# Reordering the attention turn of a fused adaLN block: scatters of rows spread over two slots, first bf16 parts one slot later, row maxima stored and loaded ahead of the later key parts

## The chip, the cores and the metric

The kernel runs on one core of one Trainium2 chip. The metric is device time in microseconds (us) of the whole program; lower is better.

## The reference, cut to what matters

Input is 32 batch rows of 256 tokens by 128 features. Each goes through an adaLN block: a gated linear attention, and then a feed-forward block which is itself an attention and a mixture of experts.

```python
h = _layernorm(x, axis=-1) * (1 + ca) + sa
x = x + ga * gla(h, ...)                         # gated linear attention
h = _layernorm(x, axis=-1) * (1 + cb) + sb
x = x + gb * ffn(h, ...)
# inside ffn, for h of one batch row:
x = h + mla_attention(rmsnorm(h, norm1_w), ...)  # 16 heads of 8, latent of 64, rotary q and k, causal softmax
x = x + moe(rmsnorm(x, norm2_w), ...)            # 4 experts, argmax gate, hidden 512
```

The change touches only the middle stage: `mla_attention` of all 32 batch rows and the sorting of tokens by expert.

## The kernel before, in words

The program has three stages: the linear attention, then the **attention turns** of `feed_forward`, then the experts' tiles and the output. In the attention stage each of the five engines (TensorE, VectorE, ScalarE, GpSimd and the DMA queue of SyncE) runs its own `body(i, on_)` for turn numbers `i` from -4 to 34. The loop in `turns` holds turns 6 to 26 (three turns per pass, 21 in all); the others are written out one by one, and in them only the steps run whose batch exists. Every engine takes its instructions strictly in the order written, and semaphores with names such as `rt_ready` tie them together.

A turn is a software pipeline over eight batches. Step names give the batch that a step works on: `NORM` = i+4 (layernorm, scale and shift), `PROJ` = i+3 (latent, q and k projections, rotary), `STACK` = i+2 (k's parts and the load of the stacked q and k), `MAXI` = i+1 (scores for the row maxima), `PROB` = i and `LATE` = i-1 (scores again, exponentials, values), `TAIL` = i-2 (output projection, rmsnorm, gate) and `ROUTE` = i-3 (place of each token in the list of its expert). A turn has eight slots, `j` = 0 to 7, and each step stands in a fixed slot of each engine.

The steps that the change and the prediction touch:

- **Parts.** Rotated q and k are float32, and are split in three bf16 parts. GpSimd adds the two rotary halves (`rotated`, tile `rt`, L1058); ScalarE copies it to bf16, the first part (`part`, L1150, `p0_ready`); VectorE subtracts (`rest_of`, L1302, tile `rr`); ScalarE copies that, the second part (`p1_ready`); VectorE subtracts again (`last_part`, L1349, `parts_ready`). The DMA queue stores each to `parts_dram` (`part_store`, L936), two or three copies or one, and later loads the stack of 48 rows to `qs` and `ks` (L970, L972). x=0 is q (PROJ, slots 4 to 6), x=1 is k (STACK, slots 0 to 2 of the next turn).
- **Maxima.** VectorE reduces 12 banks of scores to `nm` (L1278). GpSimd's `largest_in_parts` splits them in bf16 parts `nparts` (L1045 to L1051, slot 7). TensorE transposes them (L1637, slot 1), ScalarE copies them out as `nT` (L1184), the queue stores them to `negmax_dram` (L951) and loads them back as three rows of `qs` (L959). The first scores of PROB in slot 4 (L1534) wait for that load (`negmax_in`).
- **Masks.** GpSimd's `keys_after_queries` zeroes the upper triangle of each tile of exponentials (L1036, one or two per slot, eight per turn).
- **Rows.** VectorE's `place_rows` finds the row of each token (L1329 to L1342, slot 1). GpSimd scatters the 256 normed tokens `a2` with two indirect DMAs (L1105, slot 6).
- **Reciprocal roots.** `rstd` on GpSimd, two instructions (L1026 and L1029), serves four norms: `ln_rs` (slot 1), `la_rs` (slot 3), `s2r` (slot 4), `s1r` (slot 5).
- **Chains.** In slot 5 VectorE scales `a` by `s2r` (L1389) and TensorE transposes it (L1521) before the scores of slot 6 (L1534) and the k projection (L1674). In slot 7 VectorE picks the expert (`choose`, L1307 to L1321), rotates k (`rotate`, L1295) and normalises (`normalised`, L1286 and L1289, `on_ready`); at the start of the next turn TensorE's L1610 waits for that, and behind it stand the scores of all of slot 0.

Of the kernel before, what the change touches and what calls it, by code (L numbers as in the profile page):

```python
# [19 lines left out]
TB = T // P  # L20
# [697 lines left out]
def feed_forward(nc, out, x_res, ident, mhalf, rowmod_dram, constants):  # L718
# [21 lines left out]
    with ExitStack() as ctx:  # L740
# [175 lines left out]
        def _(sp):  # L916
# [22 lines left out]
            def body(i, on_):  # L939
                if on_(NORM):  # L940
# [3 lines left out]
                      .then_inc(mod_in, 16)  # L944
                if on_(STACK):
                    part_store(i + STACK, 1, 0)
                if on_(PROB):
# [4 lines left out]
                if on_(STACK):  # L952
                    part_store(i + STACK, 1, 1)
                    part_store(i + STACK, 1, 2)
                if on_(PROB):
# [4 lines left out]
                                 maxima.rearrange("o a h t -> (o a) (h t)")).then_inc(negmax_in, 16)  # L960
                if on_(STACK):
                    s = i + STACK
                    sp.wait_ge(parts_out[0], 48 * (s.n + 1))
                    wait(sp, "prob_mm", s + -3)
                    if isinstance(s.n, int) and s.n == 0:
                        sp.wait_ge(zeros_set, 6)
                    sin = stack_in[s.par]
                    qd, kd = (x[:, :, :].rearrange("r h t -> r (h t)") for x in (qs[s.par], ks[s.par]))
                    sp.dma_start(qd[KROWS:KROWS + MROWS, :], qd[P - MROWS:P, :]).then_inc(sin, 16)
                    sp.dma_start(qd[0:KROWS, :], parts_dram[bass.ds(s.n, 1), 0].rearrange("o r h t -> (o r) (h t)"))                      .then_inc(sin, 16)  # L970
                    sp.wait_ge(parts_out[1], 48 * (s.n + 1))
                    sp.dma_start(kd[0:KROWS, :], parts_dram[bass.ds(s.n, 1), 1].rearrange("o r h t -> (o r) (h t)"))                      .then_inc(sin, 16)  # L972
# [43 lines left out]
        def _(pool):  # L1016
# [43 lines left out]
            def body(i, on_):  # L1060
                for j in range(SLOTS):
                    lag, p = probability_step(j)
                    if j == 0 and on_(STACK):
                        rotated(i + STACK, 1)
# [28 lines left out]
                    if j == 5 and on_(NORM):  # L1093
                        s = i + NORM
                        rstd(s, s1[:, :], s1e, s1r, EPS_RMS, 1.0 / D, "f_sq", "f_eps2", "f_rstd2", "a1_ready")
                    if j == 7 and on_(MAXI):
                        largest_in_parts(i + MAXI)
                    if j == 6 and on_(ROUTE):

# [3 lines left out]
                        apart(pool)  # L1103
                        for t in range(TB):
                            pool.indirect_dma_start(rows_dram[:, :], bass.IndirectOffsetOnAxis(row_at[:, t:t + 1], 0),  # L1105
                                                    a2[s.par][:, t, :], None).then_inc(rows_out, 16)
# [19 lines left out]
        def _(act):  # L1126
# [38 lines left out]
            def body(i, on_):  # L1165
                for j in range(SLOTS):
# [7 lines left out]
                    if j == 0 and on_(TAIL):  # L1174
                        s = i + TAIL
                        copied(s, "onTp", ("wo_mm", s + -1), onT[:, :], PS[:, MB, T:2 * T], "onT_ready")
                    if j == 0 and on_(STACK):
                        part(i + STACK, 1, 0, rt, "rt_ready", "p0_ready")
                    if j == 1 and on_(PROB):
# [6 lines left out]
                    if j == 1 and on_(STACK):  # L1186
                        part(i + STACK, 1, 1, rr, "rr1_ready", "p1_ready")
                    if j == 2 and on_(LATE):
                        values_out(i + LATE, 0)
                    if j == 3 and on_(TAIL):  # L1190
                        squares(i + TAIL, "r_ready", "t_eps", sqk, s2, "t_sq")
                    if j == 4 and on_(NORM):
                        squares(i + NORM, "h_ready2", "f_eps2", sqj, s1, "f_sq")
                    if j == 4 and on_(PROJ):
                        part(i + PROJ, 0, 0, rt, "rt_ready", "p0_ready")
                    if j == 5 and on_(PROJ):
# [4 lines left out]
                                       bias=lnb[:, 0:1]).then_inc(S["laT_ready"], 1)  # L1201
                        part(s, 0, 1, rr, "rr1_ready", "p1_ready")
                    if j == 6 and on_(TAIL):
                        s = i + TAIL
                        copied(s, "a2Tp", ("lg_mm", s + -1), a2T[:, :], PS[:, MB, T:2 * T], "a2T_ready")
                    if j == 6 and on_(LATE):
                        values_out(i + LATE, 1)
                    if j == 7 and on_(NORM):
                        s = i + NORM
# [37 lines left out]
        def _(dve):  # L1247
# [104 lines left out]
            def body(i, on_):  # L1352
                for j in range(SLOTS):
                    lat = PS[:, MB, 0:TB * LAT].rearrange("p (t c) -> p t c", t=TB)
                    if j == 1 and on_(STACK):
                        rest_of(i + STACK, 1)
                    if j == 2 and on_(STACK):
                        last_part(i + STACK, 1)
# [36 lines left out]
                    if j == 3 and on_(PROJ):  # L1395
                        rotate(i + PROJ, 0, "q_mm")
                    if j == 5 and on_(PROJ):
                        rest_of(i + PROJ, 0)
                    if j == 6 and on_(PROJ):
                        last_part(i + PROJ, 0)  # L1400
                    if j == 7 and on_(TAIL):
                        choose(i + TAIL)
                    if j == 7 and on_(PROJ):
                        rotate(i + PROJ, 1, "k_mm")
                    if j == 7 and on_(LATE):
# [393 lines left out]
```

## Time and profile before

| | us |
|---|---|
| median of 3 runs | 1375.21 |
| lowest and highest run | 1372.72, 1375.29 |
| the profiled execution | 1373.22 |
| its span in the profile | 1371.0 |
| busy: TensorE, VectorE, ScalarE, GpSimd | 1076.1, 969.5, 642.8, 658.1 |
| mean granted TensorE clock | 0.937 of full |
| turns of the loop (21) | 427.0 |

The span is the time from the first to the last instruction on the chip. The time of a run holds 2.2 us more than the span of the same execution. No engine is busy all of the time: the stage of turns is held by waits between engines that each take instructions in order, so the totals alone don't say what bounds it.

### The profile page before, as it was taken

How to read it: one execution, taken by the hardware profiler on the slowest of the kernel's cores; microseconds unless marked ns; L12 is line 12 of the kernel's file. 1: busy time of each engine (PE TensorE's matmuls, PEld its weight loads, DVE VectorE, ACT ScalarE, POOL GpSimd, SP SyncE). 2: the span in 40 equal slices, each digit the busy share in tenths (PEclk: the TensorE clock that was granted, in tenths of full speed). 3: DMA queues.
4: the chain of work that ended last, by engine and by line, in shares of the span. 5: the costliest groups of instructions: out<-in, count | busy, mean ns of one | idle time of the engine just before them, and what ended most of it. 6: DMA issues, size and time to landing. Idle time of an engine off the chain costs nothing.

```text
span 1371.0 us, 34018 instructions
## 1 busy us (share of the span) xinstructions
PE 1076.1 (78%) x9664; PEld 770.8 (56%) x9664; DVE 969.5 (71%) x2464; ACT 642.8 (47%) x1553; POOL 658.1 (48%) x1056
## 2 busy tenths in 40 slices
PE   3778888888875378888888888888888873999950
PEld 1456455454644246565566656666566552999950
DVE  2858788777874478887887877887887733555547
ACT  2433444545341236566565656656556551444420
POOL 0522222122222547677677777777676553344420
PEclk9889999999997589999999999999999995999985
DMA  7100000000000354434434434434443401221138
GB/s 215 37 5 5 8 4 8 4 8 4 4 8 4 74 113 105 94 90 101 93 91 95 102 85 92 104 89 92 99 96 87 82 11 30 56 57 54 57 89 245
DMA packets 112770, 92.43 MB, mean 67 GB/s; under 512 B 12739, under 2 KB 104547, under 8 KB 109318
## 3 DMA queue, kind: packets, MB, share of 16 engines
q1 hardware_dynamic: 108358, 82.75, 25.6%
q0 software_dynamic: 4352, 8.96, 2.0%
q8 instruction: 28, 0.46, 0.1%
q14 instruction: 32, 0.26, 0.1%
HBM read 51.44 MB, written 39.44 MB: 66 GB/s over the span
## 4 chain that ended last, share of the span: by engine, by line
PE 18%; issue 14%; POOL 12%; DVE 8%; DMA 7%; ACT 6%; SPq 1%; POOLq 1%; ACTq 1%; DVEq 0%
PE PS L1745 5%; PE PS L1732 5%; ACT pexp L1138 4%; DMA qs<-negmax_dram 3%; POOL rt L1058 3%; POOL rows_dram L1105 2%; POOL pexp L1036 2%; PE PS L1742 1%; DVE nm L1278 1%; ACT parts L1150 1%; PE PS L1534 1%; DMA rt<-rowmod_dram 1%; DMA o_sb<-y_dram 1%; PE PS L1557 1%; PE PS L1521 1%
## 5 line engine op out<-in xcount | busy, mean ns | idle before, releaser
L1278 DVE TENSOR_REDUCE nm<-PS 128x2 f32<-128x512 f32 (+1 forms) x384 | 255.6, 684 | 76.5 <-PE PS L1574 43.4
L1138 ACT ACTIVATE pexp<-PS 128x512 f32<-128x512 f32 x384 | 214.0, 592 | 115.5 <-PE PS L1534 71.6
L1036 POOL TENSOR_SCALAR_AFFINE_SELECT pexp<-pexp 128x512 f32<-128x512 f32 x256 | 164.0, 641 | 111.3 <-ACT pexp L1138 110.4
L1121 POOL DMA_INDIRECT y_dram<-rt,to x68 | 66.7, 980 | 103.4 <-ACT rt L1237 80.5
L1557 PE MATMUL PS<-pexp,v 128*32 128x256 f32 (+1 forms) x2048 | 110.4, 333 | 1.3 <-ACT o_sb L1144 0.9
L1582 PE MATMUL PS<-ks,qs 128*128 128x256 bf16 x512 | 99.4, 277 | 0.0
L1534 PE MATMUL PS<-qs,ks 128*128 128x256 bf16 x512 | 83.0, 278 | 12.3 <-DMA qs<-negmax_dram 11.0
L1577 PE MATMUL PS<-above_sb,ident_b 128*128 128x256 bf16 x256 | 71.7, 280 | 23.8 <-DVE nm L1278 20.7
L221 POOL TENSOR_SCALAR ln_ve<-ln_mv 128x4 f32<-128x4 f32 x16 | 3.7, 230 | 168.5 <-DVE ln_mv L367 168.5
L564 PE MATMUL PS<-qg_bd,kg 128*128 128x512 f32 x128 | 59.1, 604 | 26.9 <-DVE sg L429 25.1
L1557 PEld LDWEIGHTS PS<-pexp,v 128*32 128x32 f32 x2048 | 53.8, 109 | 45.3 <-issue 19.2
L1745 PE MATMUL PS<-pexp 128*128 128x128 f32 x544 | 76.7, 285 | 0.0
L1105 POOL DMA_INDIRECT rows_dram<-a,row_at x64 | 65.0, 1015 | 23.1 <-issue 19.8
L1732 PE MATMUL PS<-o_sb,pexp 128*128 128x128 f32 x544 | 75.2, 281 | 0.0
L237 POOL TENSOR_TENSOR x_res<-x_res,yg 128x512 f32 (+1 forms) x16 | 20.3, 1266 | 108.8 <-DVE yg L403 108.8
L1150 ACT ACTIVATE parts<-rt 128x256 bf16<-128x256 f32 x64 | 26.7, 416 | 97.6 <-POOL rt L1058 97.5
L1242 ACT ACTIVATE pexp<-PS 128x512 f32<-128x512 f32 x68 | 40.6, 597 | 59.6 <-PE PS L1745 45.3
L550 PE MATMUL PS<-wvg,hT 128*128 128x512 f32 x128 | 60.8, 619 | 9.7 <-DVE og L472 9.7
L1475 DVE COPY pexp<-w 128x512 f32 x68 | 32.7, 481 | 49.8 <-PE PS L1745 34.2
L1745 PEld LDWEIGHTS PS<-pexp 128*128 128x128 f32 x544 | 67.3, 195 | 0.0
L1732 PEld LDWEIGHTS PS<-o_sb,pexp 128*128 128x128 f32 x544 | 66.1, 192 | 0.4
L319 ACT ACTIVATE sq<-PS 128x1024 f32<-128x1024 f32 x16 | 16.4, 1025 | 103.9 <-PE PS L593 103.9
(235 smaller groups left out, 2901.4 us busy)
## 6 DMA issues: line engine op xcount, KB each, us to landing
parts_dram<-parts SPq DMA_DIRECT2D x64, 192.0 KB, 2.1
qs<-parts_dram SPq DMA_DIRECT2D x32, 384.0 KB
ks<-parts_dram SPq DMA_DIRECT2D x32, 384.0 KB
parts_dram<-parts SPq DMA_DIRECT2D x64, 128.0 KB, 1.8
pexp<-rows_dram SPq DMA_DIRECT2D x68, 64.5 KB, 1.8
mod_bc<-rowmod_dram SPq DMA_DIRECT2D x32, 128.0 KB
parts_dram<-parts SPq DMA_DIRECT2D x64, 64.0 KB, 1.5
o_sb<-y_dram SPq DMA_DIRECT2D x16, 256.0 KB, 3.8
```

The costliest lines, as they stand in the source:

```text
L550: pe.matmul(PS[:, 4 + j, :], hT[:, j * P:(j + 1) * P], wvg[:, :], start=True, stop=True)\
L1036: pool.affine_select(out=buf, in_=buf, compare_op=ALU.is_ge, fill=0.0, base=0, pattern=[[0, 4], [1, P]], channel_multiplier=-1).then_inc(S ...
L1105: pool.indirect_dma_start(rows_dram[:, :], bass.IndirectOffsetOnAxis(row_at[:, t:t + 1], 0), a2[s.par][:, t, :], None).then_inc(rows_out, 16)
L1121: pool.indirect_dma_start(y_dram[:, :], bass.IndirectOffsetOnAxis(to[n.c % 4][:, 0:1], 0), ys[n.c % 4][:, :], None).then_inc(y_out[n.c % 4 ...
L1138: act.activation(pexp[:, hg % 2, x * 512:(x + 1) * 512], PS[:, PB[g % 2], :], ACT.Exp, scale=float(MD) ** -0.5).then_inc(S["prob_ready"], 1)
L1278: dve.tensor_reduce(to, PS[:, XB[g % 2], :].rearrange("p (h k) -> p h k", h=heads), AX.X, ALU.max, negate=True)\
L1534: mm = pe.matmul(bank[:, c * T:(c + 1) * T], k[:, 4 * hg + 2 * x + c, 0:P], q[:, 4 * hg + 2 * x + c, :], start=True, stop=True)
L1557: mm = pe.matmul(PS[32 * c:32 * c + 32, OB, o], v1[s.par][:, kt, rd, e, c, :], pexp[:, hg % 2, pr], start=(kt == 0 and e == 0), stop=(kt = ...
L1577: pe.matmul(bank.rearrange("p (h k) -> p h k", h=2)[:, :, P:2 * P], ident_b[:, :], above[:, :].unsqueeze(1).broadcast_to([P, 2, P]), start ...
L1582: mm = pe.matmul(bank[:, c * T:(c + 1) * T], q[:, h, P:2 * P], k[:, h, :], start=False, stop=True, skip_group_check=True)
L1732: mm = pe.matmul(bank, hidT[n.par][:, m, :], w2_now[n.par][:, m, :], start=False, stop=(m == HT - 1))
L1745: mm = pe.matmul(PS[:, HB[n.par], m * P:(m + 1) * P], w1_now[n.par][:, m * P:(m + 1) * P], xsT[n.par][:, :], start=False, stop=True, skip_ ...
```

## The change

Five moves, none of which removes or adds an instruction:

1. **DMA queue.** The order was: k's first part, maxima out, k's second and third part, maxima in, stack. It is now: maxima out, k's first part, maxima in, k's second and third part, stack.
2. **GpSimd.** The two scatters of L1105 stood together at the end of slot 6. One now stands at the end of slot 3 and one at the end of slot 5. The splitting of the maxima stands at the head of slot 7, ahead of the masks.
3. **ScalarE.** Each copy to bf16 stands one slot later: k's first from slot 0 to slot 1 and second from 1 to 2, q's first from slot 4 to slot 5 (behind `laT`) and second from 5 to 6.
4. **VectorE, k.** `rest_of` moves from slot 1 to slot 2 and `last_part` from slot 2 to slot 3.
5. **VectorE, q.** `rest_of` moves from slot 5 to slot 6, and `last_part` from slot 6 to slot 7. In slot 7 the order was choose, rotate k, normalise; it is now rotate k, last part, choose, normalise.

```diff
 # DMA queue
-                if on_(STACK):
-                    part_store(i + STACK, 1, 0)
                 if on_(PROB):
                     s = i + PROB
                     wait(sp, "nT_ready", s)
                     maxima = negmax_dram[bass.ds(s.n, 1)]
                     sp.dma_start(maxima.rearrange("o a h t -> (o a h) t"), nT[:, :]).then_inc(negmax_out, 16)
                 if on_(STACK):
-                    part_store(i + STACK, 1, 1)
-                    part_store(i + STACK, 1, 2)
+                    part_store(i + STACK, 1, 0)
...
                                  maxima.rearrange("o a h t -> (o a) (h t)")).then_inc(negmax_in, 16)
                 if on_(STACK):
+                    part_store(i + STACK, 1, 1)
+                    part_store(i + STACK, 1, 2)
 # GpSimd
                 for j in range(SLOTS):
                     lag, p = probability_step(j)
+                    if j == 7 and on_(MAXI):
+                        largest_in_parts(i + MAXI)
...
-                    if j == 7 and on_(MAXI):
-                        largest_in_parts(i + MAXI)
-                    if j == 6 and on_(ROUTE):
+                    if j in (3, 5) and on_(ROUTE):
...
-                        for t in range(TB):
+                        for t in (j // 2 - 1,):
 # ScalarE
-                    if j == 0 and on_(STACK):
-                        part(i + STACK, 1, 0, rt, "rt_ready", "p0_ready")
...
                     if j == 1 and on_(STACK):
-                        part(i + STACK, 1, 1, rr, "rr1_ready", "p1_ready")
+                        part(i + STACK, 1, 0, rt, "rt_ready", "p0_ready")
                     if j == 2 and on_(LATE):
                         values_out(i + LATE, 0)
+                    if j == 2 and on_(STACK):
+                        part(i + STACK, 1, 1, rr, "rr1_ready", "p1_ready")
...
-                    if j == 4 and on_(PROJ):
-                        part(i + PROJ, 0, 0, rt, "rt_ready", "p0_ready")
...
-                        part(s, 0, 1, rr, "rr1_ready", "p1_ready")
+                        part(s, 0, 0, rt, "rt_ready", "p0_ready")
...
+                    if j == 6 and on_(PROJ):
+                        part(i + PROJ, 0, 1, rr, "rr1_ready", "p1_ready")
 # VectorE
-                    if j == 1 and on_(STACK):
+                    if j == 2 and on_(STACK):
                         rest_of(i + STACK, 1)
-                    if j == 2 and on_(STACK):
+                    if j == 3 and on_(STACK):
                         last_part(i + STACK, 1)
...
-                    if j == 5 and on_(PROJ):
+                    if j == 6 and on_(PROJ):
                         rest_of(i + PROJ, 0)
-                    if j == 6 and on_(PROJ):
+                    if j == 7 and on_(PROJ):
+                        rotate(i + PROJ, 1, "k_mm")
                         last_part(i + PROJ, 0)
                     if j == 7 and on_(TAIL):
                         choose(i + TAIL)
-                    if j == 7 and on_(PROJ):
-                        rotate(i + PROJ, 1, "k_mm")
```

## Rows read from the trace of the kernel before

**Rows 1.** Stretches: length, busy us per engine, granted clock, DMA share, GB/s.
```profile
441.00:608.70 167.70, 119.90 (x1085) 82.61 (x1085) 122.20 (x319) 80.63 (x235) 104.80 (x187) 0.86 0.43 94
608.70:1035.70 427.00, 366.66 (x3823) 257.45 (x3823) 342.81 (x945) 257.57 (x736) 306.23 (x568) 1.00 0.41 94
1035.70:1147.00 111.30, 86.51 (x918) 60.06 (x918) 64.95 (x192) 56.52 (x154) 63.05 (x115) 0.91 0.23 52
```

**Rows 2.** Instructions in order of time, TensorE: start, length, idle before it.
```profile
873.87 0.17 PE L1610 MATMUL PS<-pick,before_sb 128*128 128x8 bf16 x1 [0.79 <-DVE on L1289]
...
893.74 0.17 PE L1610 MATMUL PS<-pick,before_sb 128*128 128x8 bf16 x1 [0.78 <-DVE on L1289]
...
934.45 0.17 PE L1610 MATMUL PS<-pick,before_sb 128*128 128x8 bf16 x1 [0.78 <-DVE on L1289]
```

**Rows 3.** Waits of the 21 loop turns: total us, times, longest.
```profile
ACT parts L1150 <- POOL rt L1058: 66.4, 42, 2.2
PE PS L1610 <- DVE on L1289: 17.3, 22, 0.8
DVE a L1389 <- POOL s2r L1029: 11.2, 20, 1.0
DVE rr L1302 <- ACT parts L1150: 9.2, 21, 0.8
PE PS L1674 <- ACT v L1222: 7.9, 21, 0.4
PE PS L1534 <- DMA qs<-negmax_dram: 7.8, 16, 0.8
```

**Rows 4.** The turn from 873.87, in order of time, GpSimd.
```profile
881.67 0.74 POOL L1077 TENSOR_TENSOR r_res<-xc,mod_bc 128x256 f32 x1 [0.19 <-POOL xc L1074]
...
883.42 0.71 POOL L1029 TENSOR_TENSOR la_rs<-la_ve,mhalf 128x2 f32<-128x2 f32 x1 [0.15 <-POOL la_ve L1026]
884.44 0.64 POOL L1036 TENSOR_SCALAR_AFFINE_SELECT pexp<-pexp 128x512 f32<-128x512 f32 x1 [0.31 <-ACT pexp L1138]
```

**Rows 5.** Groups of GpSimd's instructions, loop turns: busy, mean ns, idle before.
```profile
L1105 POOL DMA_INDIRECT rows_dram<-a,row_at x42 | 42.5, 1013 | 12.6 <-issue 12.6
```

**Rows 6.** The turn from 873.87, in order of time, VectorE.
```profile
876.69 0.43 DVE L1302 TENSOR_TENSOR rr<-rt,parts 128x256 f32<-128x256 f32 x1 [0.29 <-ACT parts L1150]
...
886.24 0.94 DVE L1389 TENSOR_SCALAR a<-r_res,s2r 128x128 f32 x2 [0.28 <-POOL s2r L1029]
...
889.34 0.42 DVE L1349 TENSOR_TENSOR parts<-rr,parts 128x256 bf16<-128x256 f32 x1
890.54 0.69 DVE L1278 TENSOR_REDUCE nm<-PS 128x2 f32<-128x512 f32 x1 [0.79 <-PE PS L1582]
...
891.56 0.17 DVE L1312 TENSOR_TENSOR hit<-lg,lmax 128x8 f32<-128x8 f32 x1
```

**Rows 7.** The same turn, in order of time, TensorE.
```profile
887.33 0.41 PE L1521 MATMUL PS<-ident_sb,a 128*128 128x128 f32 x2
887.58 0.79 PE L1534 MATMUL PS<-qs,ks 128*128 128x256 bf16 x4
...
889.05 0.70 PE L1674 MATMUL PS<-laT,wuk 128*128 128x256 f32 x2 [0.35 <-ACT v L1222]
```

**Rows 8.** In order of time before the loop, VectorE and GpSimd.
```profile
545.43 0.58 DVE L1312 TENSOR_TENSOR hit<-lg,lmax 128x8 f32<-128x8 f32 x1
...
545.35 0.64 POOL L1036 TENSOR_SCALAR_AFFINE_SELECT pexp<-pexp 128x512 f32<-128x512 f32 x1 [0.67 <-ACT pexp L1138]
```

**Rows 9.** One stretch of the loop, columns as in rows 1.
```profile
741.50:743.50 2.00, 2.00 (x12) 1.64 (x10) 1.28 (x3) 1.62 (x6) 0.70 (x2) 0.50 1.06 180
```

**Rows 10.** In order of time, turns outside the loop, VectorE and TensorE.
```profile
470.04 0.43 DVE L1302 TENSOR_TENSOR rr<-rt,parts 128x256 f32<-128x256 f32 x1 [1.28 <-ACT parts L1150]
...
1082.55 0.61 PE L1534 MATMUL PS<-qs,ks 128*128 128x256 bf16 x4 [1.54 <-DMA qs<-negmax_dram]
...
1110.44 0.27 PE L1637 MATMUL PS<-ident_b,nparts 128*48 128x128 bf16 x2 [1.73 <-POOL nparts L1051]
```

## The prediction

> **What bounds the kernel now.** I read the table of stretches first, to see how large the stage is that the change touches. The attention turns take 706 us of the 1371: 168 written-out turns at the start, 427 in the loop, 111 at the end [rows 1]. In the loop TensorE is busy 86%, VectorE 80%, GpSimd 72%, ScalarE 60%: nobody is full, so the length of a turn is that of a chain through several in-order engines. Next the instructions in order of time give that length. L1610 starts once per turn: the stretch of the loop was cut from its first start to its last, so 21 turns take 427.0 us [rows 1], 20.33 each, but they are not alike. The turn from 873.87 takes 19.87, and the two from 893.74 take 40.71, of which the second has the loop's jump in it and about 20.84 [rows 2]. So every third turn costs 1 us extra.
>
> The waits name what the change aims at: ScalarE waits 66.4 us for GpSimd's `rt` before a first part, VectorE 9.2 us for that part, TensorE 7.8 us for the load of the maxima [rows 3]. The chain of waits shows what closes the circle: at the end of a turn TensorE waits 0.8 for VectorE's `on` every time; `on` follows the last reduction of the maxima; that follows the k projection and, before it, the transposes of `a`; `a` follows `s2r` on GpSimd; and `s2r` stands behind `la_rs` and one mask [rows 2, 4, 6, 7]. The large wait of ScalarE hangs on the same GpSimd queue. GpSimd is off the bound by its busy share and on it by its order in slots 2 to 4.
>
> **The change part by part, in the turn from 873.87** (19.87 us, no jump in it).
>
> *K's parts on VectorE.* `rest_of` waited 0.29 for ScalarE [rows 6]; a slot later the first part has long been there, so the 0.29 goes, and over the loop at most 9.2/21 = 0.44 per turn [rows 3]. Both subtractions still stand before the statistics of the latent, so only the wait is saved there, and TensorE's own pace gives back about half of it: I take 0.13. Against it, `last_part` now starts about 7.7 us into the turn, beside GpSimd's `r_res` at 7.80 to 8.54 (881.67 less 873.87) [rows 4], which itself comes up to 0.5 sooner; before, it lay beside an idle GpSimd. A VectorE instruction with operands in SBUF that started 0.08 after a GpSimd mask took 0.58 [rows 8] where that operation takes 0.17 without one [rows 6]. Price of the overlap: 0 to 0.3. Net for `la_rs`: between 0.13 earlier and 0.17 later; I take 0.05 earlier.
>
> The Trainium skill says the same of the mechanism (SBUF — State Buffer, "Who interferes with whom"): a VectorE instruction with two SBUF inputs contends with a GpSimd instruction that reads SBUF, and whoever comes second waits. By that rule the loss is the larger end, and the turn comes out about 0.1 longer than by my middle; the row agrees that such a pair collides.
>
> *First scatter in slot 3.* It stands directly between `la_rs` and the mask, that is, on the chain. One costs GpSimd 1.01 and 0.30 of issue ahead of it, 1.31 [rows 5]. Its cover is the 0.31 that the mask waited for exponentials [rows 4]. So the mask, `s2r`, `rt` and VectorE's `a` come 1.00 later. VectorE had waited 0.28 for `s2r` already [rows 6], so no slack is left there.
>
> *What ScalarE gives back.* ScalarE's q part no longer blocks the third exponentials of PROB, so TensorE's scores of slot 6 don't stall in the middle (0.79 where four such matmuls take 0.61) and `v` is copied sooner, which ends the wait of 0.35 [rows 7]. These two are 0.53; the pipelining they broke is worth up to 0.16 more. I take 0.6. The k projection and all behind it are then 1.00 - 0.6 = 0.4 later, 0.35 with the 0.05 above.
>
> *Slot 7.* Q's `last_part` moves from a place where VectorE then idled 0.79 for TensorE to one ahead of `choose` and `normalised`, and delays `on` by its 0.42, 0.34 from start to start [rows 6]. The order of `rotate` and `choose` changes nothing for `on`, as both precede it.
>
> *Second scatter, maxima, queue.* The second scatter (1.31) stands in slot 5, behind `s1r`, and delays only a mask whose users come at the end of the turn. With both out of slot 6 the maxima's parts and k's `rt` come over 1 us sooner, and the maxima's load no longer queues behind two stores that wait for k's parts. In most turns both are hidden (worth 0). Their worth is in every third turn: there the jump delays `rt`, the first part, and through VectorE and the queue the load, and TensorE waits 0.6 to 0.8 for it. With the parts a slot later and the load sooner I take the whole extra 1 us of those turns as gone.
>
> *Sum of the loop.* 19.87 + 0.35 + 0.34 = 20.56 in every turn against a mean of 20.33: 21 x 0.23 = +4.8.
>
> *Turns outside the loop.* Filling: VectorE waited 1.28 for a first part ahead of the layernorm's statistics [rows 10]; now these go first and the whole fill chain moves up about 1.3 there. With two shorter waits of the kind in later turns I estimate -3 (bounds 0 and -5). Draining: TensorE waited 1.54 for the maxima's load and 1.73 for their parts [rows 10], -3.2; against it the scatter ahead of `s2r` costs about 1.3 in the second last such turn and 0.5 in others: net -1.4 (bounds +2 and -4). Together -4.4.
>
> *Total.* +4.8 - 4.4 = +0.4 on the profiled execution's 1373.2 us. That one lies 2.0 below the median of the runs shown (1375.2), so the forecast is **1375 us**, no change. Below 0.2% (2.8 us) a difference can't be told from none by this measurement.
>
> **The rivals.**
>
> *Near tie (the forecast), 0.40.* Its own range is 1369 to 1381: `la_rs` from 0.13 early to 0.17 late and the bounds of fill and drain.
>
> *The scatter is absorbed, 0.28, faster.* If VectorE or TensorE is late at `a` for another reason, for example as in turns with the jump, the 1.00 costs nothing and ScalarE's release counts in full. Then a turn is 19.87 + 0.34 - 0.35 = 19.86, or 19.9, which gives 21 x -0.43 = -9.0, with -4.4 -13.4: 1362. For it speaks that TensorE, the busiest engine, keeps 14% idle; against it that VectorE already waits for `s2r` in 20 of 21 turns [rows 3].
>
> *Contention and clock, 0.27, slower.* `choose` now stands at the end of slot 7, beside GpSimd's mask that comes after the maxima's parts, where it used to lie beside the scatters. One small operation there can take 0.4 more (0.58 for 0.17 [rows 8]), directly on the way to `on`. A turn of 20.97 gives 21 x 0.64 = +13.4, with -4.4 +9.0: 1384. It decides from a turn of 20.54 on (there the loop loses what fill and drain give). The clock works the same way: once in the loop, after TensorE had idled twice close together, the granted clock was 0.50 (1.2 GHz) through a stretch of 2.00 us in which TensorE was never idle [rows 9]. That loses at most 1.0 us, most of it beside other waits; I estimate 0.3. The new order has three gaps of about 1.1 us per turn (for `on`, for the rotated q, for `a`). If each turn paid 0.3, 21 turns would add 6.3, 1381.
>
> The Trainium skill (TensorE: Matmul & The Clock Gate, Part 1) says that the chip grants TensorE's clock by how busy it has been; by that rule longer gaps speak against the change, and the one slow stretch in the trace agrees.
>
> *None of the moves lies on the path, 0.05.* 1375, the same.
>
> **Chances and range.** Faster: all of the second case and 0.10 of the first, 0.38. Within 0.2%: 0.22 of the first and the last, 0.27. Slower: the third and 0.08 of the first, 0.35. As both outer cases hold much, the range reaches to both: 1362 to 1385.
>
> **What would show it.** Right: ScalarE's wait for `rt` falls from 66.4 to under 20, the wait of TensorE for the maxima is almost gone, all turns are of one length of 20.4 to 20.7, the wait of `a` for `s2r` grows from 11.2 to over 20, that of L1610 for `on` from 17.3 to about 25. Wrong: a turn near 19.9 (the scatter was covered), `last_part` or `choose` at twice their length (contention), or a granted clock under 1.00 in the loop. The forecast fails also if the jump's extra 1 us stays (+7 us).

## The result, and the profile after

The changed kernel takes 1400.26 us (median of 4 runs, 1398.69 to 1402.80) where the kernel before takes 1373.97 beside it: the ratio is **1.019, with a 95% interval of 1.0175 to 1.0206**. The change makes the kernel slower by 26 us, and the time lies outside the forecast's range of 1362 to 1385. The profiled execution took 1399.43 with a span of 1397.2, 26.2 more than the one of before.

First the stretches, cut at the same places as before (the loop from the first start of L1608 to the last; L1608 is L1610 of before, and most lines of this kernel are one to three lower than there). Columns as in [rows 1].

```profile
441.00:616.39 175.39, 119.68 (x1085) 84.30 (x1085) 127.41 (x319) 82.41 (x235) 108.14 (x193) 0.85 0.41 90
616.39:1057.63 441.24, 352.44 (x3822) 258.00 (x3823) 353.40 (x945) 264.67 (x735) 316.61 (x568) 1.00 0.41 91
```

The fill is 7.7 longer, the loop 14.2 (21.01 per turn for 20.33), and what follows the loop, up to the end of the span, 4.3. The loop's granted clock is 1.00, as before, so the clock takes no part in the loop's loss. Now the starts of one turn on TensorE, and the waits of the loop (line of the wait, total us, times, longest), to be read beside [rows 2] and [rows 3].

```profile
868.64 0.17 PE L1608 MATMUL PS<-pick,before_sb 128*128 128x8 bf16 x1 [1.44 <-DVE on L1288]
...
883.39 0.41 PE L1519 MATMUL PS<-ident_sb,a 128*128 128x128 f32 x2 [1.42 <-DVE a L1388]
...
884.40 0.60 PE L1672 MATMUL PS<-laT,wuk 128*128 128x256 f32 x2
...
889.64 0.17 PE L1608 MATMUL PS<-pick,before_sb 128*128 128x8 bf16 x1 [1.44 <-DVE on L1288]
```

```profile
PE PS L1608 <- DVE on L1288: 30.2, 21, 1.5
PE PS L1519 <- DVE a L1388: 29.6, 21, 1.4
...
DVE a L1388 <- POOL s2r L1028: 27.4, 21, 1.4
...
ACT parts L1149 <- POOL rt L1057: 26.7, 21, 1.3
...
PE PS L1532 <- DMA qs<-negmax_dram: 1.5, 1, 1.5
```

All 21 turns are now 20.98 to 21.12 long. The jump's extra 1 us is gone and so is the wait for the maxima (1.5 in one turn, where it was 7.8 in 16), but every turn pays more than the short turn of before did, 21.00 for 19.87. GpSimd and VectorE show where, in the same turn; the counterparts are [rows 4] and [rows 6].

```profile
878.10 0.71 POOL L1028 TENSOR_TENSOR la_rs<-la_ve,mhalf 128x2 f32<-128x2 f32 x1 [0.15 <-POOL la_ve L1025]
878.99 1.06 POOL L1104 DMA_INDIRECT rows_dram<-a,row_at  x1 [0.18 <-issue]
880.07 0.65 POOL L1035 TENSOR_SCALAR_AFFINE_SELECT pexp<-pexp 128x512 f32<-128x512 f32 x1
...
881.15 0.72 POOL L1028 TENSOR_TENSOR s2r<-s2e,mhalf 128x2 f32<-128x2 f32 x1 [0.15 <-POOL s2e L1025]
881.86 0.71 POOL L1057 TENSOR_TENSOR rt<-rt 128x256 f32<-128x256 f32 x1
882.53 0.62 POOL L1035 TENSOR_SCALAR_AFFINE_SELECT pexp<-pexp 128x512 f32<-128x512 f32 x1
...
888.11 0.64 POOL L1035 TENSOR_SCALAR_AFFINE_SELECT pexp<-pexp 128x512 f32<-128x512 f32 x1
...
876.35 0.57 DVE L1348 TENSOR_TENSOR parts<-rr,parts 128x256 bf16<-128x256 f32 x1
...
882.01 1.23 DVE L1388 TENSOR_SCALAR a<-r_res,s2r 128x128 f32 x2 [1.38 <-POOL s2r L1028]
...
887.00 0.41 DVE L1348 TENSOR_TENSOR parts<-rr,parts 128x256 bf16<-128x256 f32 x1
...
888.25 0.51 DVE L1320 SCALAR_TENSOR_TENSOR pick<-hits,hit 128x8 bf16<-128x8 f32 x1
```

The scatter stands between `la_rs` and the mask, and `s2r` starts 12.51 into the turn (881.15 less 868.64). Three VectorE instructions are longer than before. `a` takes 1.23 where it took 0.94; it starts beside `rt` and a mask follows at once, and it ends with that mask (883.24 and 883.15). `pick` takes 0.51 where it took 0.17, and ends with the mask of 888.11 (888.76 and 888.75). K's `last_part` takes 0.57 for its 0.42, beside `r_res` and the start of a mask. Before, on VectorE:

```profile
892.10 0.17 DVE L1321 SCALAR_TENSOR_TENSOR pick<-hits,hit 128x8 bf16<-128x8 f32 x1
```

The 0.94 of `a` isn't its own length either. Its two halves, one for each half of the tokens, are one instruction each. In the kernel before, the first half starts 0.07 after `rt` on GpSimd (886.24 and 886.17), takes 0.75 and ends 0.09 after it, and the second takes 0.28. In a late turn without `rt` and mask there, both halves take 0.28 to 0.29 and `a` takes 0.48. So `a` loses some 0.46 beside `rt` in every version of the table below; what the change adds is the mask on its second half (0.66). No run moved `rt` away. GpSimd and VectorE of before:

```profile
886.17 0.73 POOL L1058 TENSOR_TENSOR rt<-rt 128x256 f32<-128x256 f32 x1
...
1131.69 0.48 DVE L1389 TENSOR_SCALAR a<-r_res,s2r 128x128 f32<-128x128 f32 x2 [2.76 <-POOL s2r L1029]
```

The same places of one turn in each version make a table: us from the turn's start to an instruction's start, with the length of `a` and `pick`, the two that stretch. It is the turn from 873.87 of before [rows 2] and the turn with the same number in the others (for the changed kernel the one from 889.64, in which `a` takes 1.34).

| | turn | `s2r` | `a` (length) | transpose of `a` | k projection | `pick` (length) | `on` |
|---|---|---|---|---|---|---|---|
| before | 19.87 | 11.64 | 12.37 (0.94) | 13.46 | 15.18 | 18.23 (0.17) | 19.29 |
| changed | 21.00 | 12.52 | 13.27 (1.34) | 14.76 | 15.77 | 19.62 (0.51) | 20.43 |
| `scatters_back` | 19.31 | 11.20 | 11.92 (1.33) | 13.40 | 14.41 | 18.27 (0.17) | 18.74 |
| `only_scatters` | 21.20 | 12.15 | 12.90 (0.95) | 14.00 | 15.71 | 19.56 (0.17) | 20.63 |
| `queue_only` | 19.66 | 11.44 | 12.16 (0.95) | 13.35 | 14.97 | 18.02 (0.17) | 19.09 |
| `q_undone` | 19.42 | 11.21 | 11.93 (0.94) | 13.28 | 14.73 | 17.78 (0.17) | 18.85 |
| `k_undone` | 18.98 | 10.85 | 11.58 (1.33) | 13.05 | 14.06 | 17.92 (0.18) | 18.41 |
| `mask_behind` | 20.61 | 12.51 | 13.27 (0.95) | 14.36 | 15.37 | 19.23 (0.51) | 20.04 |

### The profile page after: what moved, and what is told of

It is laid out like the page before. It is cut to its first block, busy times and chain, and to the rows that moved or that the text cites. A ratio compares the mean times of both kernels' runs of the same rounds, so it can differ in the third digit from the quotient of the medians.

```text
span 1397.2 us, 34057 instructions
## 1 busy us (share of the span) xinstructions
PE 1060.7 (76%) x9664; PEld 773.6 (55%) x9664; DVE 987.7 (71%) x2464; ACT 652.1 (47%) x1553; POOL 670.1 (48%) x1056
## 4 chain that ended last, share of the span: by engine, by line
PE 27%; DVE 14%; issue 9%; POOL 7%; DMA 5%; ACT 3%; DVEq 1%; SPq 0%; POOLq 0%; ACTq 0%
PE PS L1743 5%; PE PS L1730 4%; PE PS L1519 2%; DVE parts L1348 2%; DVE nm L1277 2%; PE PS L1532 2%; PE PS L1555 2%; PE PS L1568 2%; POOL rows_dram L1104 2%; DVE rt L1294 2%; POOL pexp L1035 2%; DVE a L1388 1%; POOL s2r L1028 1%; PE PS L1572 1%; ACT pexp L1137 1%
## 5 line engine op out<-in xcount | busy, mean ns | idle before, releaser
L1035 POOL TENSOR_SCALAR_AFFINE_SELECT pexp<-pexp 128x512 f32<-128x512 f32 x256 | 167.6, 655 | 127.3 <-ACT pexp L1137 123.2
L1532 PE MATMUL PS<-qs,ks 128*128 128x256 bf16 x512 | 79.1, 278 | 6.2 <-DMA qs<-negmax_dram 6.1
L1104 POOL DMA_INDIRECT rows_dram<-a,row_at x64 | 67.7, 1058 | 21.8 <-issue 11.7
L1519 PE MATMUL PS<-ident_sb,a 128*128 128x128 f32 x128 | 27.2, 296 | 66.1 <-DVE a L1388 45.3
L1388 DVE TENSOR_SCALAR a<-r_res,s2r 128x128 f32 (+1 forms) x64 | 38.8, 646 | 47.0 <-POOL s2r L1028 43.1
```

What stands on the lines that cost most here:

```text
L1035: pool.affine_select(out=buf, in_=buf, compare_op=ALU.is_ge, fill=0.0, base=0, pattern=[[0, 4], [1, P]], channel_multiplier=-1).then_inc(S ...
L1532: mm = pe.matmul(bank[:, c * T:(c + 1) * T], k[:, 4 * hg + 2 * x + c, 0:P], q[:, 4 * hg + 2 * x + c, :], start=True, stop=True)
```

## The experiments

Sixteen versions ran. "Turn" is the loop's length over 21; times are medians, with the ratio to the kernel before that ran beside them and its 95% interval. The first question was which of the five moves makes the loss, and whether by its place on a chain or by contention.

**`scatters_back`**: the changed kernel, both scatters in slot 6 again.

```diff
-                    if j in (3, 5) and on_(ROUTE):
+                    if j == 6 and on_(ROUTE):
-                        for t in (j // 2 - 1,):
+                        for t in range(TB):
```

> The changed kernel with both scatters together in slot 6 again, and all else changed. Theory S (the first scatter, alone on GpSimd's path between la_rs and the mask, is the largest part of the loss): mask, s2r, rt and a come about 1.0 sooner, a (0.94 again) no longer meets the mask, pick 0.17 again; a loop turn falls from 21.05 to 19.3 to 19.8, the program to 1366 to 1376. Rival (the loss is made in slot 7 and by contention that has nothing to do with the scatter): the turn stays at 20.6 or above, the program at 1390 or more.

1357.51, **0.989 (0.986 to 0.992)**, turn 19.38. The four other moves together gain 16 us; the scatters take that back and 26 more. `s2r` is 1.31 sooner than in the changed kernel (12.51 and 11.20), the whole of one scatter with its issue and no cover. The turn is inside what theory S expected, the program is 8 us faster than its range. One part of it missed: `a` keeps its 1.33, as `rt` and the mask follow `s2r` here too. In order of time, GpSimd and VectorE:

```profile
875.34 0.73 POOL L1057 TENSOR_TENSOR rt<-rt 128x256 f32<-128x256 f32 x1
876.01 0.64 POOL L1035 TENSOR_SCALAR_AFFINE_SELECT pexp<-pexp 128x512 f32<-128x512 f32 x1
...
875.40 1.33 DVE L1388 TENSOR_SCALAR a<-r_res,s2r 128x128 f32 x2
```

**`only_scatters`**: the kernel before with `j in (3, 5)` and `for t in (j // 2 - 1,)`, and nothing else.

> The kernel before with only the two scatters moved, to the end of slots 3 and 5. Theory S: the first one costs 1.0 on a, of which nothing is given back since ScalarE's parts stand where they stood; but q's last part is still in VectorE's idle time. Turn 20.9 (against a mean of 20.33), program about 1388. Rival (a scatter alone is absorbed by waits elsewhere and only the moves together cost): turn 20.2 to 20.4, program 1372 to 1377.

1405.09, 1.023 (1.020 to 1.025), turn 21.43: above both theories, the scatters alone cost more than the whole change. In the turn of the table that is 1.33. `a` is only 0.53 later, since with slot 6 empty the turn's first steps on GpSimd, and with them `la_rs`, come 0.46 sooner. The other 0.80 is a collision at `choose` that the two scatters used to keep away; GpSimd and VectorE in order of time:

```profile
911.46 0.65 POOL L1036 TENSOR_SCALAR_AFFINE_SELECT pexp<-pexp 128x512 f32<-128x512 f32 x1
...
912.21 0.63 POOL L1036 TENSOR_SCALAR_AFFINE_SELECT pexp<-pexp 128x512 f32<-128x512 f32 x1
...
911.90 0.97 DVE L1312 TENSOR_TENSOR hit<-lg,lmax 128x8 f32<-128x8 f32 x1
```

`hit`, 0.17 long when alone, starts inside one mask and ends with the next (912.87 and 912.84). In the kernel before, the same instruction lay beside a scatter and took 0.17.

**`scatters_3_6` and `scatters_5_6`**: the changed kernel with the two scatters in slots 3 and 6, and in slots 5 and 6 (`j in (3, 6)` with `t = j // 6`; `j in (5, 6)` with `t = j - 5`).

> The changed kernel with the first scatter in slot 3 as changed and the second back at the end of slot 6. Theory (two costs: the place in slot 3 is on the path of a, 1.35 per turn; and the scatters at the end of slot 6 keep masks away from VectorE's choose, so pick is 0.51 instead of 0.17): the second scatter restores part of the cover, pick falls to 0.17, the turn to 20.65 to 20.75, the program to about 1391. Rival (no such cover, the collision comes from last_part's place alone): turn 21.0, program 1399.

> The changed kernel with the first scatter at the end of slot 5 and the second at the end of slot 6: none is ahead of s2r. Theory: nearly all of the loss goes, the turn is 19.3 to 19.7 and the program 1358 to 1366, as with both scatters in slot 6. Rival (any spreading of the scatters costs, wherever they stand): turn above 20.2, program above 1375.

With 3 and 6: 1394.95, 1.015 (1.012 to 1.017), turn 20.73. The chain to `a` is as in the changed kernel, and 0.28 per turn come back: the second scatter stands ahead of the maxima's splitting again and pushes it and the mask behind it later, so that `pick`, now 0.20 long, lies beside a short instruction of the splitting and is over before the mask. The scatter itself ends 0.74 before `pick` starts. GpSimd and VectorE in order of time:

```profile
903.58 1.06 POOL L1104 DMA_INDIRECT rows_dram<-a,row_at  x1 [0.17 <-issue]
...
905.32 0.24 POOL L1048 TENSOR_TENSOR nparts<-nr,keep 128x32 bf16<-128x32 f32 x1
...
905.84 0.64 POOL L1035 TENSOR_SCALAR_AFFINE_SELECT pexp<-pexp 128x512 f32<-128x512 f32 x1
...
905.38 0.20 DVE L1320 SCALAR_TENSOR_TENSOR pick<-hits,hit 128x8 bf16<-128x8 f32 x1
```

With 5 and 6: 1354.00, 0.985 (0.982 to 0.987), turn 19.38. Spreading as such costs nothing; a scatter ahead of `s2r` costs 1.35 per turn, and taking the second one away from ahead of the maxima's splitting about 0.3.

**`q_part_last` and `k_part_later`**: the changed kernel with q's `last_part` behind `normalised`, and with k's `last_part` behind `rotate(i + PROJ, 0, "q_mm")`.

> The changed kernel with q's last_part behind normalised, at the end of slot 7. Theory (last_part costs its 0.34 on the way to on, and pushes choose's pick beside GpSimd's mask, 0.51 instead of 0.17, another 0.35): the turn falls from 21.05 to 20.3 to 20.4, the program from 1400 to about 1386. If only the 0.34 counts and the collision stays or moves: turn 20.7, program 1392. Rival (the k projection and the reductions set the turn, slot 7 has slack): turn 21.0, program 1399 to 1401.

> The changed kernel with k's last_part behind the rotation of q in slot 3, so that it is out of the way of the latent's statistics. Theory (it delays la_rs by its 0.57 in the loop and by its 0.90 in the written-out turns, where it lies beside GpSimd): a loop turn loses 0.2 to 0.5, the program comes to 1387 to 1395. Rival (VectorE waits for TensorE's latent there anyway, la_rs does not depend on it): turn 21.0, program 1398 to 1402; or dearer, if the later load of ks makes TensorE wait in slot 4.

The first: 1393.55, 1.015 (1.013 to 1.018), turn 20.75. It saves 0.26; `pick` still meets the mask (0.54). That is the middle case of the expectation, in which the collision stays. The second: 1390.37, 1.012 (1.009 to 1.015), turn 20.57. `la_rs` starts at 9.03 instead of 9.46, and the whole chain follows it: k's `last_part`, which I had taken as free beyond its wait, was on the path.

**`mask_behind`**: the changed kernel with the mask of slot 5 behind `s1r`.

```diff
-                    if on_(lag):
+                    if on_(lag) and j != 5:
                         keys_after_queries(i + lag, p // 2, p % 2)
...
                         rstd(s, s1[:, :], s1e, s1r, EPS_RMS, 1.0 / D, "f_sq", "f_eps2", "f_rstd2", "a1_ready")
+                    if on_(lag) and j == 5:
+                        keys_after_queries(i + lag, p // 2, p % 2)
```

> The changed kernel with GpSimd's mask of slot 5 behind s1r in place of ahead of it, so that rt and then s1r run beside VectorE's a, and not rt and a mask. Theory (a takes 1.23 in place of 0.94 because it runs beside the mask; its second half waits): a takes 0.94, the k projection comes 0.3 sooner, turn 20.7 to 20.8, program about 1393. Rival (a is long beside rt or s1r as well, or the later mask delays the second scatter and the last masks by as much): a stays at 1.2 or the turn at 21.0, program 1398 to 1402.

1390.12, 1.012 (1.007 to 1.016), turn 20.62. `s2r` starts at the same time as in the changed kernel (12.51), `a` takes 0.95, and the turn is 0.39 shorter. That is the price of the mask's collision with `a` by itself; `a` still runs beside `rt`. GpSimd and VectorE in order of time:

```profile
896.03 0.71 POOL L1057 TENSOR_TENSOR rt<-rt 128x256 f32<-128x256 f32 x1
...
897.22 0.70 POOL L1028 TENSOR_TENSOR s1r<-s1e,mhalf 128x2 f32<-128x2 f32 x1
897.89 0.64 POOL L1035 TENSOR_SCALAR_AFFINE_SELECT pexp<-pexp 128x512 f32<-128x512 f32 x1
...
896.08 0.95 DVE L1390 TENSOR_SCALAR a<-r_res,s2r 128x128 f32 x2 [1.27 <-POOL s2r L1028]
```

**`queue_only` and `parts_only`**: the kernel before with the queue's move alone, and with ScalarE's and VectorE's moves alone.

> The kernel before with only the DMA queue's move: maxima out and in ahead of the second and third part of keys. Theory (it takes the 0.6 to 0.8 that TensorE waits for the maxima's load in the turns with the jump, and some of the wait in the drain, and by itself no more): turn 19.9 to 20.1, program 1363 to 1369. Rival (in the jump's turns something else is late by as much, the wait only changes its name): turn 20.3, program 1372 to 1376.

> The kernel before with only ScalarE's and VectorE's moves of the parts (queue, scatters and the splitting of the maxima as before). Theory: these moves make the whole gain of the version with the scatters back (1357.5): turn 19.3 to 19.6, program 1357 to 1364. Rival (in the jump's turns the load of the maxima stays late behind the two stores, since k's parts are now a slot later, and the queue's move is needed to make use of them): the parts alone gain less than half, program 1366 or more, or lose.

The queue alone: 1365.22, 0.994 (0.992 to 0.996), turn 19.84; every third turn is still 0.5 longer (20.18 for 19.67), half of the jump's extra. The turn of the table gets 0.2 shorter as well, which the prediction had at nothing. The parts alone (the theory that they make the gain falls): 1477.21, **1.074 (1.069 to 1.078)**, turn 23.71. With k's parts a slot later and the queue in its old order, the maxima's load stands behind stores that wait for those parts. TensorE waits 68.7 in 21 turns for it, and the clock falls too: four matmuls that take 0.61 take 1.04 behind one such wait, and the granted clock of the loop is 0.87, with that of the changed kernel at 1.00. The queue, and then TensorE, in order of time:

```profile
943.45 2.46 SPq L936 DMA_DIRECT2D parts_dram<-parts  x2
946.17 0.29 SPq L959 DMA_DIRECT2D qs<-negmax_dram  x1
```

```profile
941.12 0.61 PE L1533 MATMUL PS<-qs,ks 128*128 128x256 bf16 x4
...
948.33 1.04 PE L1533 MATMUL PS<-qs,ks 128*128 128x256 bf16 x4 [3.13 <-DMA qs<-negmax_dram]
```

The waits of its loop, and the loop as a stretch:

```profile
PE PS L1533 <- DMA qs<-negmax_dram: 68.7, 21, 3.5
```

```profile
630.29:1128.20 497.91, 393.77 (x3822) 289.10 (x3823) 357.22 (x945) 264.13 (x735) 312.01 (x567) 0.87 0.36 81
```

**`k_undone`, `q_undone`, `maxima_last`**: `scatters_back` with k's parts, or q's parts and the order of rotate and choose, or the splitting of the maxima where they stood before.

> The version with both scatters back in slot 6 (loop turn 19.38, loop begins at 611.3, program 1357.5), with k's parts where they stood before as well: slots 0 and 1 on ScalarE, 1 and 2 on VectorE. Theory (k's later parts cost the fill about 3 to 4 through the load of ks, and in the loop their last part delays la_rs by up to 0.57, though the wait for rt comes back): loop begins at 606 to 608, turn 19.3 to 19.6, program 1352 to 1358. Rival (the moves of k are the main gain, 0.3 to 0.44 of a turn by the wait of rest_of and by the jump): turn 19.7 to 19.9, program 1363 to 1368.

> The version with both scatters back in slot 6, with q's parts where they stood before: slots 4 and 5 on ScalarE, 5 and 6 on VectorE, rotate k behind choose. Theory (on ScalarE q's first part blocks exponentials and v, as forecast 0.6 per turn; on VectorE the old place saves 0.34 and leaves choose under the cover of the scatters): turn 19.5 to 19.7, program 1361 to 1366. Rival (ScalarE's release is hidden without the scatter in slot 3): turn 19.0 to 19.2, program 1350 to 1354.

> The version with both scatters back in slot 6, with the splitting of the maxima at the end of slot 7 again. Theory (with the scatters in slot 6 and the queue's new order it is hidden either way): turn 19.3 to 19.45, program 1356 to 1359. Rival (the last part of nm's split is then late for TensorE's transposes in slot 1, or the mask ahead meets choose): turn 19.6 or more, program above 1361.

K undone: 1348.91, 0.981 (0.978 to 0.985), turn 19.24. The later k parts cost 0.14 per turn on the whole: two turns in three are 0.33 shorter without them, every third is 0.25 longer by what is left of the jump's extra. The theory had more of the gain ahead of the loop (a start at 606 to 608) and missed: the loop starts at 613.5 in the profiled execution, 1.1 sooner than in `scatters_back` if both are measured from the first L1626. Its granted clock from 486 to 551 was 0.89, though, where `scatters_back` had 0.95, and the three other executions took 4.4 to 5.5 us less. So the gain ahead of the loop may be larger; no trace shows it. Q undone: 1357.46, 0.987 (0.984 to 0.991), turn 19.45; the moves of q are worth 0.07, just less than theory had it. Maxima last: 1367.27, 0.996 (0.994 to 0.998), turn 19.81. The splitting at the head of slot 7, which I had called hidden, is worth 0.43 per turn: without it a mask follows the scatters at once, and `pick` takes 0.56. GpSimd and VectorE in order of time:

```profile
888.74 0.96 POOL L1104 DMA_INDIRECT rows_dram<-a,row_at  x1 [0.30 <-issue]
889.71 0.65 POOL L1035 TENSOR_SCALAR_AFFINE_SELECT pexp<-pexp 128x512 f32<-128x512 f32 x1
...
889.18 0.56 DVE L1320 SCALAR_TENSOR_TENSOR pick<-hits,hit 128x8 bf16<-128x8 f32 x1
```

Here `pick` ends as the mask's row begins (889.74 and 889.71). So by its row it overlaps only the scatter, beside which it takes 0.17 in `scatters_back`; the two differ in what comes next on GpSimd. That the mask holds something from before its recorded start fits, but no run shows it.

**Towards a better version**: `back_k_later` is `scatters_back` with k's `last_part` behind the rotation of q; `spread_kq` is `scatters_5_6` with that and with q's `last_part` behind `normalised`; `spread_kq_mask` has the mask of slot 5 behind `s1r` too; `spread_q_mask` is the same with all of k's parts where they stood before.

> Both scatters in slot 6 and k's last_part behind the rotation of q, all else as changed. Theory (last_part delays la_rs by its 0.57 and the mask before s2r then still has up to 0.5 of slack to the exponentials): turn 18.9 to 19.1, program 1348 to 1353. Rival (VectorE waits elsewhere, the two gains don't add): turn 19.3, program 1357.

> The changed kernel with scatters at the end of slots 5 and 6, k's last_part behind the rotation of q, and q's last_part behind normalised. Theory (the savings add, each is on the chain of its own stretch of the turn: 0.26 for k's from 19.38, 0.34 for q's): turn 18.75 to 18.9, program 1342 to 1348. Rival (TensorE's own work or another wait takes over): turn 19.1 or more, program 1349 or more.

> The same with the mask of slot 5 behind s1r as well. Theory: a takes 0.94 in place of 1.33, turn 18.4 to 18.5, program 1335 to 1341. Rival: no further gain, since the sums of slot 6 or the exponentials now set TensorE's pace: turn as in the version without this move.

> Scatters at the end of slots 5 and 6, the mask of slot 5 behind s1r, q's last_part behind normalised, and k's parts where they stood before. Theory (the fill gets back 3 to 6, the loop stays near the 18.63 of the version with k's last part behind the rotation): program 1333 to 1340. Rival (without k's moves the wait of rest_of and the jump's wait come back): turn 18.9 or more, program 1342 or more.

| | us | ratio (95%) | turn | first L1626 to first L1608 |
|---|---|---|---|---|
| `back_k_later` | 1354.14 | 0.987 (0.984 to 0.990) | 19.12 | 93.9 |
| `spread_kq` | 1341.53 | 0.976 (0.971 to 0.982) | 18.76 | 92.8 |
| `spread_kq_mask` | 1339.98 | 0.976 (0.972 to 0.981) | 18.63 | 92.2 |
| `spread_q_mask` | **1331.29** | **0.970 (0.966 to 0.973)** | 18.69 | 87.4 |

`spread_kq` and `back_k_later` came within 0.02 per turn and 1.2 us of what their theories had; `spread_kq_mask` missed by 0.13 per turn and `spread_q_mask` did better than its range. `spread_q_mask` is 3.0% faster than the kernel before and 4.8% faster than the changed one (0.970 over 1.019). The last column is the first turns of the fill (87.6 before, 91.3 in the changed kernel): k's last part, the later it stands, the later it makes the first loads of `ks`. What a later k part saves in the loop it loses there in part: `back_k_later` gains 5.4 us in the loop over `scatters_back` (21 x 0.26) and loses 3.6 ahead of it. In `spread_kq_mask` the mask's collision with `a` is gone (0.94), yet the turn falls by 0.13 only and not by 0.4: TensorE no longer waited for `a` in `spread_kq` (0.3 in all of the loop), so its length was mostly covered.

## Why the prediction was wrong, point by point

**What bounds the kernel**: right. The chain over `la_rs`, mask, `s2r`, `a`, k projection, last reductions and `on` is the one along which every difference of the table travels.

**First scatter in slot 3**: the direction was right, the cover was not. I took 1.31 less 0.31 of wait for exponentials, +1.00. In the changed kernel that wait is gone, since other moves bring the turn's first half forward (`queue_only` has `s2r` 0.20 sooner, `q_undone` and `scatters_back` 0.43), and the price is the full 1.31 (12.51 against 11.20 of `scatters_back`). Seen from before, `s2r` is 0.88 later, which looks near the forecast's 1.00 (0.95 with its 0.05 for `la_rs`) by luck: it is the sum of two terms that I had not seen apart.

**What ScalarE gives back**: near in size, 0.6 forecast, 0.71 measured between the transpose of `a` and the k projection (1.72 before, 1.01 after), but it isn't all ScalarE's. In `q_undone`, which has the other moves without those of q, the same stretch is 1.45: the wait for `v` is still there (0.25), and the four matmuls take 0.60 in place of 0.79. So q's moves account for 0.44 of it, and the stall of the scores went with the others.

**The failed step in the loop is the contention.** The sum had no term for VectorE and GpSimd instructions that meet, except 0 to 0.3 at k's `last_part`. ScalarE's release also frees the exponentials of the mask of slot 5, which now follows `rt` at once and meets `a` (with `q_undone` it does not, and `a` takes 0.94): +0.39, in no term of mine. And `pick` meets a mask: +0.34. I had that second collision as a rival (+0.4 at `choose`, chance 0.27) and left it out of the sum. The k projection is then +0.58 (forecast +0.35), and the turn +1.13 (forecast +0.69): 0.58, 0.33 for q's last part as forecast, 0.34 for `pick`, less 0.12, of which 0.10 is the k projection's own shorter time (0.70 and 0.60). Over 21 turns the missing 0.45 is 9.5 us. The rival's turn of 20.97 was right to 0.04, in part by luck: it added 0.4 at `choose` to the forecast, where the runs show 0.34 there and another 0.23 ahead of the k projection, less 0.12 elsewhere. Its mechanism was right.

The Trainium skill (SBUF — State Buffer, "Who interferes with whom") lets a VectorE instruction with two SBUF inputs contend with GpSimd's reads, and names `tensor_scalar` among those that can take the port they share, for the whole of an instruction. `pick` and `hit` are of the first kind and `a` is of the second; the traces agree, with 0.51 for 0.17, 0.97 for 0.17, and halves of `a` of 0.66 to 0.76 for 0.28. An estimate by that rule is that a mask of 0.64 costs at most about its own length; the most seen at `choose` is 0.80, where two masks stood in a row.

**Slot 7, the second scatter, the maxima at the head**: "hidden, worth 0" missed. Together they set what lies beside `choose` on GpSimd. The second scatter's move loses 0.28 (`scatters_3_6`), and the maxima's move gains 0.43 (`maxima_last`, with both scatters in slot 6).

**The jump**: right. Its extra 1 us is gone in all turns; the queue's move takes one half, and the later k parts most of the rest (0.67 extra in `k_undone`, 0.09 in `scatters_back`).

**K's parts on VectorE**: near. `la_rs` is 0.08 earlier (forecast 0.05). But `scatters_back` against `k_undone` shows that the later parts cost 0.35 at `la_rs` in turns without a jump (9.46 and 9.11 into the turn). So the 0.08 is what other moves gain there less that cost. The queue alone gains nothing at `la_rs` (9.55, as before); the queue, q's parts and the maxima together gain 0.44 (`k_undone`). Which of these it is stays open.

**Turns outside the loop** are the second failed step, and the larger. Forecast -4.4, measured +12.0 (7.7 and 4.3), 16.4 of the 25.8 us by which the profiled time missed. The first L1608 (L1610 of before) and the start of the loop, before and then changed:

```profile
548.01 0.17 PE L1610 MATMUL PS<-pick,before_sb 128*128 128x8 bf16 x1 [1.24 <-DVE on L1289]
...
608.70 0.17 PE L1610 MATMUL PS<-pick,before_sb 128*128 128x8 bf16 x1 [0.82 <-DVE on L1289]
```

```profile
551.62 0.17 PE L1608 MATMUL PS<-pick,before_sb 128*128 128x8 bf16 x1 [1.50 <-DVE on L1288]
...
616.39 0.17 PE L1608 MATMUL PS<-pick,before_sb 128*128 128x8 bf16 x1 [1.51 <-DVE on L1288]
```

I had looked for waits that would go and not asked what a written-out turn is: three ahead of the loop and two behind it hold nearly every step and pay the loop's loss. They are 21.5 to 21.8 long now, and were 19.1 to 19.7 but for one; their sum is +4.1 and +4.6. The early fill is another +3.7. The statistics did come sooner, as foretold (the transpose of `la` at 476.05, where it began at 476.66), but what follows waits for k's last part:

```profile
481.31 0.61 PE L1568 MATMUL PS<-above_sb,ident_b 128*128 128x512 bf16 x1 [1.49 <-DMA ks<-parts_dram]
```

With `k_undone` that wait is not there, and the wait for the first maxima's load falls from 2.8 in the changed kernel to 0.9, while TensorE waits 7.0 for reductions up to 551, in place of 4.7. How the 3.7 divides among the moves stays open.

**The rivals**: contention and clock came true in its first half; the clock stayed at 1.00 in the loop, though each turn has three gaps on TensorE of 1.25 to 1.44 (for the rotated q, for `a`, for `on`). That the scatter is absorbed fell: VectorE waits 27.4 for `s2r` where it waited 11.2 [rows 3]. That nothing is on the path fell with it. Of the signs of being right, one more missed: ScalarE's wait for `rt` fell to 26.7 and not to under 20.

## What to carry to other kernels

Moving an instruction off one place of an in-order engine also uncovers what stood beside it: write down for every short VectorE instruction of the critical chain what GpSimd will do at that time after the change, and price each pair as a sure term where both read SBUF. Ask of the length before, too, whether it is the instruction's own: the 0.94 of `a` held a collision already. A wait that covers a cost must be looked up in the kernel after all moves, since another move may be the one that removes it. And price written-out turns with the same per-turn sum as the loop before looking for what is special in them.

## What the runs showed of the hardware

A GpSimd scatter by indirect DMA costs its queue 1.31 (0.95 to 1.06, and 0.18 to 0.30 of issue) but leaves a VectorE instruction beside it at its own length (`hit` 0.17 in the kernel before, halves of `a` 0.28). Exceptions are `pick` in `maxima_last` and `parts_only` (0.56 and 0.57) and one `hit` after the loop of `scatters_3_6` (0.35), each beside a scatter that a mask follows at once. A mask held a short one up to 0.80, and `rt` held the first half of `a` to 0.75 for 0.28. And the worth of a queue's order depends on what stands beside it: the parts' moves lose 7.4% in the queue's old order, where the queue's own move gains 0.6%, and together with the maxima at the head of slot 7 they stand in a version that is 1.1% faster than before.
